# The bias term of a mixture of experts: routing weights normalised once, stacked as float16 parts, multiplied in float16

### What does this kernel compute?

```python
x = x + attention(layernorm(x))                 # 16 heads of 64, 1024 keys, then a norm
z = layernorm(x)
route_w = softmax(z @ Wr + br)                  # 8 experts
mask = one_hot(top_k(route_w, 2)).sum(-2)
routed = route_w * mask
routed = routed / routed.sum(axis=-1, keepdims=True)
h = relu(einsum('bsd,edh->ebsh', z, W1) + b1)   # hidden size 512
expert_out = einsum('ebsh,ehd->ebsd', h, W2) + b2
x = x + einsum('bse,ebsd->bsd', routed, expert_out)
```

### What was edited?

The softmax's division by the sum over all 8 experts is left out: the top two are taken from the exponentials, and their own sum alone divides them. The routing weights `rt` are rounded to float16, and a stack of 72 columns is built of them on VectorE: the rounded weights in columns 0 to 7, the remainder (float32 less rounded) in 32 to 39, the rounded weights again in 64 to 71, zeros between. `b2` is loaded three times, to rows 0, 32 and 64 of a cleared tile, and GpSimd makes of it a float16 stack, rounded in the first two places and its remainder in the third. Transposes and bias product are then float16. Stack building is at units 10 and 36, the transposes move from 13 and 45 to 14 and 46, the product from 15 and 47 to 16 and 48, its addition with it.

```diff
-ROUTING_REST, ROUTING_T, B2_TERM = (8, 35), (13, UNITS + 13), (15, UNITS + 15)
+ROUTING_REST, ROUTING_T, B2_TERM = (8, 35), (14, UNITS + 14), (16, UNITS + 16)
+HIGH_A, LOW_B, HIGH_C = 0, 32, 64
+STACK_ROWS = HIGH_C + EXPERTS
+ROUTING_STACK = HLAG + FC, 36
...
# the loads (SyncE's queue)
-            sp.dma_start(b2_sb[:], dram["b2"]).then_inc(s_small, 16)
+            sp.wait_ge(s_b2_clear, 1)
+            for r in (HIGH_A, LOW_B, HIGH_C):
+                sp.dma_start(b2_sb[r:r + EXPERTS, :], dram["b2"]).then_inc(s_small, 16)
...
# TensorE
             def transpose_routing(a):
-                pe.wait_ge(s_rt, a + 1)
+                pe.wait_ge(s_rt_stack, a + 1)
+                pe.wait_ge(s_ident16, 1)
                 for t in range(HT):
-                    ins = pe.transpose(psum[0:EXPERTS, 6, t * P:(t + 1) * P], rt[:, HT * a + t, :], ident[:])
+                    ins = pe.transpose(psum[0:STACK_ROWS, 6, t * P // 2:(t + 1) * P // 2].bitcast(F16),
+                                       rt_stack[:, HT * a + t, :], ident16[:])
                 ins.then_inc(s_rtt, 1)
 
             def b2_term(a):
                 pe.wait_ge(s_rts, a + 1)
+                pe.wait_ge(s_b2_low, 1)
                 for t in range(HT):
                     ins = pe.matmul(psum[:, 6, t * P:(t + 1) * P], rT[:, (HT * a + t) * P:(HT * a + t + 1) * P],
-                                    b2_sb[:], start=True, stop=True)
+                                    b2_stack[:], start=True, stop=True)
...
# GpSimd, in add_rows (attention step 55)
-                pool.wait_ge(s_small, 48)
+                pool.wait_ge(s_small, 80)
+                nc.gpsimd.tensor_copy(ident16[:], ident[:]).then_inc(s_ident16, 1)
+                nc.gpsimd.tensor_copy(b2_stack[:], b2_sb[:]).then_inc(s_b2_high, 1)
+                pool.wait_ge(s_ident16, 1)
+                pool.wait_ge(s_b2_high, 1)
+                c = slice(HIGH_C, HIGH_C + EXPERTS)
+                nc.gpsimd.tensor_tensor(b2_stack[c, :], b2_sb[c, :], b2_stack[c, :], ALU.subtract).then_inc(s_b2_low, 1)
+                pool.wait_ge(s_b2_low, 1)
...
# VectorE
+            nc.vector.memset(b2_sb[:], 0.0).then_inc(s_b2_clear, 1)
+            nc.vector.memset(rt_stack[:], 0.0).then_inc(s_stack_clear, 1)
...
             def routing(a):
...
-                link(nc.vector.reduce_sum(rs[:, 1, tt], ex[:, tt, :], AX.X))
-                link(nc.vector.reciprocal(rs[:, 2, tt], rs[:, 1, tt]))
-                link(nc.vector.tensor_tensor(pr[:, tt, :], ex[:, tt, :], rs[:, 2, tt].unsqueeze(2).to_broadcast(wide),
-                                             ALU.mult))
                 for t in tiles:
-                    ins = nc.vector.max(top[:, t, :], pr[:, t, :])
+                    ins = nc.vector.max(top[:, t, :], ex[:, t, :])
                 link(ins)
...
+            def routing_stack(a):
+                tt = slice(HT * a, HT * (a + 1))
+                dve.wait_ge(s_stack_clear, 1)
+                dve.wait_ge(s_rt, a + 1)
+                high = rt_stack[:, tt, HIGH_A:HIGH_A + EXPERTS]
+                nc.vector.tensor_copy(rt_stack[:, tt, HIGH_C:HIGH_C + EXPERTS], rt[:, tt, :])
+                nc.vector.tensor_copy(high, rt[:, tt, :]).then_inc(s_rt_high, 1)
+                dve.wait_ge(s_rt_high, a + 1)
+                nc.vector.tensor_tensor(rt_stack[:, tt, LOW_B:LOW_B + EXPERTS], rt[:, tt, :], high,
+                                        ALU.subtract).then_inc(s_rt_stack, 1)
...
                 if u >= HLAG + FC and (u - HLAG) % FC == 0:
                     add_expert((u - HLAG) // FC - 1)
+                if u in ROUTING_STACK:
+                    routing_stack(u // UNITS)
```

More of the change, by code:

```diff
@@ L210, in build_program @@
         psum = stack.enter_context(nc.psum_tensor("psum", [P, 8, 512], F32))
-        ident = sb("ident", [P, P], F32)
+        ident, ident16 = sb("ident", [P, P], F32), sb("ident16", [P, P], F16)
         xb = sb("xb", [P, KT, P], F32)
@@ L217, in build_program @@
         rows = sb("rows_sb", [P, ROWS], F32)
-        wr_sb, b2_sb = sb("wr_sb", [P, EXPERTS], F32), sb("b2_sb", [EXPERTS, P], F32)
+        wr_sb, b2_sb = sb("wr_sb", [P, EXPERTS], F32), sb("b2_sb", [STACK_ROWS, P], F32)
+        b2_stack = sb("b2_stack", [STACK_ROWS, P], F16)
         neg_half = sb("neg_half", [P, KT], F32)
@@ L246, in build_program @@
         x2_hi, x2_lo = sb("x2_hi", [P, QUERIES], F16), sb("x2_lo", [P, QUERIES], F16)
[L247 to L250, removed]
+        lg, lg2, ex, rest, wsel, rt = (sb(n, [P, QT, EXPERTS], F32)
+                                       for n in ("lg", "lg2", "ex", "rest", "wsel", "rt"))
+        top, rs = sb("top", [P, QT, 8], F32), sb("rs", [P, 2, QT], F32)
+        rt_stack, rT = sb("rt_stack", [P, QT, STACK_ROWS], F16), sb("rT", [STACK_ROWS, QUERIES], F16)
         h32, h_lo = sb("h32", [P, HBUF, HALF], F32), sb("h_lo", [P, HBUF, HALF], F16)
@@ L263, in build_program @@
         s_late = [sem(f"late_loaded{i}") for i in range(SLOTS_STAGE)]
+        s_ident16, s_b2_clear, s_b2_high, s_b2_low = (sem(n) for n in ("ident16_ready", "b2_cleared", "b2_hi_ready",
+                                                                       "b2_lo_ready"))
+        s_stack_clear, s_rt_high, s_rt_stack = (sem(n) for n in ("routing_stack_cleared", "routing_hi_ready",
+                                                                 "routing_stack_ready"))
         s_ident0, s_ident, s_half = sem("ident_cleared"), sem("ident_ready"), sem("neg_half_ready")
@@ L897, in routing_copy @@
                 act.wait_ge(s_rtt, a + 1)
-                nc.scalar.activation(rT[:, a * HALF:(a + 1) * HALF], psum[0:EXPERTS, 6, 0:HALF],
+                nc.scalar.activation(rT[:, a * HALF:(a + 1) * HALF], psum[0:STACK_ROWS, 6, 0:HALF // 2].bitcast(F16),
                                      ACT.Copy).then_inc(s_rts, 1)
@@ L1163, in attention_step @@
                     close_context(g - LAG)
-            dve.wait_ge(s_small, 48)
+            dve.wait_ge(s_small, 80)
             def attn_norm(a):
@@ L1225, in routing @@
             def routing(a):
-                tt = slice(HT * a, HT * (a + 1))
                 tiles = range(HT * a, HT * (a + 1))
-                wide = [P, HT, EXPERTS]
                 dve.wait_ge(s_le, a + 1)
-                link(nc.vector.reduce_sum(rs[:, 1, tt], ex[:, tt, :], AX.X))
-                link(nc.vector.reciprocal(rs[:, 2, tt], rs[:, 1, tt]))
-                link(nc.vector.tensor_tensor(pr[:, tt, :], ex[:, tt, :], rs[:, 2, tt].unsqueeze(2).to_broadcast(wide),
-                                             ALU.mult))
                 for t in tiles:
-                    ins = nc.vector.max(top[:, t, :], pr[:, t, :])
+                    ins = nc.vector.max(top[:, t, :], ex[:, t, :])
                 link(ins)
@@ L1244, in routing_rest @@
                     ins = nc.vector.match_replace(out=rest[:, t, :], in_to_replace=top[:, t, :],
-                                                  in_values=pr[:, t, :], imm_value=0.0)
+                                                  in_values=ex[:, t, :], imm_value=0.0)
                 link(ins)
[L1247 to L1250, removed]
+                link(nc.vector.tensor_tensor(wsel[:, tt, :], ex[:, tt, :], rest[:, tt, :], ALU.subtract))
+                link(nc.vector.reduce_sum(rs[:, 1, tt], wsel[:, tt, :], AX.X))
+                link(nc.vector.reciprocal(rs[:, 1, tt], rs[:, 1, tt]))
+                nc.vector.tensor_tensor(rt[:, tt, :], wsel[:, tt, :], rs[:, 1, tt].unsqueeze(2).to_broadcast(wide),
                                         ALU.mult).then_inc(s_rt, 1)
+            def routing_stack(a):
[8 more added lines that the diff above has]
+                                        ALU.subtract).then_inc(s_rt_stack, 1)
             def add_b2(a):
```

### Where does the old version spend its time?

The page is one execution under the profiler, slowest core; times in us unless marked ns, Lnnn a source line. Parts: engine busy times, 40 slices in busy tenths (PEclk is TensorE's granted clock), DMA queues, the critical chain, the costliest instruction groups (busy, mean ns, idle before and its releaser), DMA issues.

```text
span 235.6 us, 8452 instructions; the slowest of 8 cores (233.7 to 235.6 us)
## 1 busy us (share of the span) xinstructions
PE 227.1 (96%) x3050; PEld 168.0 (71%) x3050; DVE 176.1 (75%) x315; ACT 146.7 (62%) x223; POOL 173.2 (74%) x136
## 2 busy tenths in 40 slices
PE   6987999999999999999999999999999999999995
PEld 6922556656666755665676666788999899898994
DVE  2889569779788787878887899773878668766433
ACT  2376575585686666766756656576635576676671
POOL 5479789997486877577784968896963865867572
PEclk9999999999999999999999999999999999999999
DMA  4975753444508314360800530000000000000000
GB/s 123 262 211 129 168 126 78 181 100 105 181 5 192 119 74 107 96 179 15 190 4 4 123 82 3 0 3 3 3 3 3 6 1 3 3 0 28 3 0 25
DMA packets 11031, 17.31 MB, mean 73 GB/s; under 512 B 2024, under 2 KB 6128, under 8 KB 10992
## 3 DMA queue, kind: packets, MB, share of 16 engines
q1 hardware_dynamic: 10864, 16.76, 26.5%
q10 hardware_dynamic: 128, 0.02, 0.0%
HBM read 7.06 MB, written 0.26 MB: 31 GB/s over the span
## 4 chain that ended last, share of the span: by engine, by line
PE 89%; SPq 2%; ACT 2%; issue 2%; DMA 2%; DVE 1%; ACTq 0%; POOL 0%; DVEq 0%; POOLq 0%
PE psum L537 11%; PE psum L533 11%; PE psum L499 10%; PE psum L576 6%; PE psum L574 6%; PE psum L578 6%; PE psum L475 3%; PE psum L741 3%; PE psum L717 3%; PE psum L743 3%; PE psum L742 3%; PE psum L721 3%; PE psum L718 3%; PE psum L461 2%; DMA k_one<-k_nat 2%
## 5 line engine op out<-in xcount | busy, mean ns | idle before, releaser
L1017 POOL TENSOR_TENSOR probs_lo<-probs 128x1024 f16<-128x1024 f32 x48 | 97.9, 2048 | 31.4 <-ACT probs L871 30.3
L1101 DVE TENSOR_REDUCE mcol<-psum 128x1 f32<-128x1024 f32 x64 | 77.4, 1220 | 11.8 <-PE psum L499 11.5
L871 ACT ACTIVATE probs<-psum 128x1024 f32<-128x1024 f32 x64 | 65.5, 1025 | 31.2 <-PE psum L533 27.5
L574 PE MATMUL psum<-v_ext,probs 128*128 128x65 f16 x512 | 53.7, 192 | 0.0
L576 PE MATMUL psum<-v_ext,probs 128*128 128x64 f16 x512 | 53.7, 195 | 0.0
L578 PE MATMUL psum<-v_ext,probs_lo 128*128 128x65 f16 x512 | 53.5, 191 | 0.0
L574 PEld LDWEIGHTS psum<-v_ext,probs 128*128 128x128 bf16 x512 | 47.8, 97 | 5.7
L576 PEld LDWEIGHTS psum<-v_ext,probs 128*128 128x128 bf16 x512 | 47.6, 97 | 5.5
L578 PEld LDWEIGHTS psum<-v_ext,probs_lo 128*128 128x128 f16 x512 | 47.5, 99 | 0.0
L1035 POOL TENSOR_TENSOR h_lo<-h 128x256 f16<-128x256 f32 x48 | 31.0, 657 | 11.2 <-ACT h L909 10.1
L537 PE MATMUL psum<-q_both,k_stack 128*128 128x512 f16 (+1 forms) x160 | 38.1, 336 | 0.9 <-DMA k_one<-k_nat 0.8
(11 more groups left out here) (119 smaller groups left out, 425.7 us busy)
## 6 DMA issues: line engine op xcount, KB each, us to landing
stage<-late SPq DMA_DIRECT2D x9, 512.0 KB, 5.5
k_stack<-k_nat SPq DMA_DIRECT2D x32, 128.0 KB, 2.4
q_both<-q_nat SPq DMA_DIRECT2D x16, 128.0 KB, 2.5
k_one<-k_nat SPq DMA_DIRECT2D x16, 128.0 KB, 2.4
stage<-w_rest SPq DMA_DIRECT2D x3, 384.0 KB, 6.9
q_both<-q_nat SPq DMA_DIRECT2D x16, 64.0 KB, 2.1
xb<-x SPq DMA_DIRECT2D x2, 256.0 KB, 3.8
stage<-w_first SPq DMA_DIRECT2D x3, 128.0 KB, 4.5
```

The lines of the kernel that those rows point to most:

```text
L574: pe.matmul(o, ph, v[:, 0:HEAD + 1], start=(kt == 0 and t == 0), stop=False, skip_group_check=True)
L871: nc.scalar.activation(probs[:, g % RING, :], unit_banks(("scores", g)).rearrange("p a b -> p (a b)"), ACT.Exp, scale=SCALE).then_inc(s_ex ...
L1017: nc.gpsimd.tensor_tensor(probs_lo[:, g % RING, :], p, high_half(p), ALU.subtract).then_inc(s_lop, 1)
L1101: nc.vector.reduce_max(mcol[:, pair % 2, h, t:t + 1], unit_banks(("max", m)), AX.XY).then_inc(s_red, 1)
```

### How fast was the old version?

| | |
|---|---|
| median of 3 runs (lowest to highest) | 238.01 us (237.81 to 238.10) |
| the profiled execution, its time | 237.29 us |
| its span on the slowest core (all cores) | 235.6 us (233.7 to 235.6) |
| granted TensorE clock | 0.999 to 1.0 on every core |
| TensorE matmul busy | 227.1 us, 96% |
| VectorE, ScalarE, GpSimd busy | 176.1, 146.7, 173.2 us |
| TensorE's share of the chain that ended last | 89% |
| `probs_lo` on GpSimd, 128x1024 | 48 times, 2048 ns each |
| `h_lo` on GpSimd, 128x256 | 48 times, 657 ns each |
| second products (L741 to L743) | 3 x 128 |

### What was expected?

TensorE was taken to set the pace of the expert stage, with no other engine waited for. The sum was 238.0 less 1.5 saved plus 0.2 of waiting, 236.7 us, with a range of 236.0 to 237.7 us.

### What happened to the run time?

Faster: a run takes 0.65% less time than it did.

| | before | changed |
|---|---|---|
| median (lowest to highest) | 238.06 us (237.68 to 238.33) | 236.25 us (235.95 to 236.66) |
| ratio, 95% interval | | 0.9935 (0.9919 to 0.9950) |
| profiled execution, time | 237.29 us | 236.34 us |
| its span on the slowest core | 235.6 us | 234.8 us |
| expert stage, first to last start of a first product, all cores | 46.0 us | 45.0 us |

Now and then an execution is slow (one of before took 269.49 us); the medians here count such ones, a shift of at most 0.1 us, and the ratios and the range above leave them out. The change is 1.2 to 1.9 us faster by the interval. The traces show where 1.05 us of it is, the same on all eight cores: in the expert stage, which went from 46.02 to 44.97 us.

The account below looks back on a forecast made before the run.

Parts of the forecast that it names:

- TensorE's own list sets the stage, and the four pairs would save nearly 1.5 us.: Expert stage: two transpose pairs and two bias-product pairs on TensorE save 0.11 and 0.62 us, 0.73 us per half.
- As two float16 products each pair would cost about 0.11 us.: TensorE, expert stage: pairs of 128 columns cost about 0.11 us, estimated from 256 columns, instead of 0.22 and 0.73 us.
- A wait of 0.2 us, at the transposes of the first half.: First half: VectorE's stack ready about 194.3 us, up to 0.9 us later, transposes want it at 194.6; 0.2 us allowed.
- VectorE's three operations less and three more are even, and what it does counts only if TensorE waits for it; before the change TensorE waits for nobody.: Expert stage: VectorE loses three linked operations, 0.81 us, and gets three of like size; TensorE runs without gap or wait.
- In the second half nothing waits.: Second half of the expert stage: the distance is 10 units, so no wait is expected.
- The forecast's way to the other side: Around VectorE's routing, both halves: late stack delays hidden low parts; 1.2 us per half, 238.9 us; slower by over 0.2%: 0.07.
- GpSimd's operations and the two more loads are worth nothing.: Three small GpSimd operations follow work not wanted for some us; two added loads precede a queue pause; worth nothing.
- The time.: Whole kernel: 238.0 less 1.5 plus 0.2 gives 236.7 us; chance 0.80 of being faster by over 0.2%.

### Why the time was right, and which steps were not

The measured outcome, 236.25 us after 238.06 (0.65% faster), has one main cause: TensorE, which sets the pace of the expert stage, has 1.47 us less in its list there. The two bias products (routing weights times `b2`) take 0.12 us each beyond a plain unit of 0.66 us where they took 0.75, and the two pairs of transposes 0.11 where they took 0.22. Of the 1.47 us 0.60 is given back in a new wait for VectorE and 0.11 in the second half's logits, for a reason that no trace shows; 0.29 comes on top from a shorter VectorE list. So the stage went from 46.02 to 44.97 us, on every core.

- *TensorE's own list sets the stage, and the four pairs would save nearly 1.5 us.* Right in place and size: 0.10, 0.63, 0.11 and 0.63 us.
- *As two float16 products each pair would cost about 0.11 us.* Right, 0.11 to 0.12. But the forecast gave no reason for the old bias product's 0.73 us except its float32, and that is half of it. With the same 72 rows kept in float32 it cost 0.45 us per half, against 0.12 in float16 and 0.75 in float32 over 8 rows. So of the 0.63 us per half 0.30 is the shape and 0.33 the type; taken in the other order, by the float16 product over 8 rows at 0.32 us, 0.20 is the shape and 0.43 the type. The stack's 72 rows, meant for the three terms of the product, made it cheaper. For the transposes type and shape were not told apart.
- *A wait of 0.2 us, at the transposes of the first half.* Wrong in its place and size, and the step of the sum that failed. The stack was ready 0.6 us before they began. The wait came 8 units later, 0.60 us long, where the fifth expert takes the third's PSUM bank and VectorE's addition of the third must be done. The forecast followed VectorE's list to the new operations and stopped; it did not go on to the next thing that TensorE takes from it. Before the change TensorE and VectorE came to that point together, to 0.03 us. Now TensorE came 0.73 us earlier and VectorE 0.14. With two low parts moved from VectorE to GpSimd the wait was gone, the stage 44.3 us and the time 235.89 us where the kernel before took 237.77 beside it.
- *VectorE's three operations less and three more are even, and what it does counts only if TensorE waits for it; before the change TensorE waits for nobody.* The first two hold: its list is 0.14 us shorter at the third expert's addition. The last does not. In the second half TensorE stood 0.25 us for a low part behind the routing. With the division left out alone the kernel took 237.51 us against 237.77 (stage 45.7 us), mostly that wait.
- *In the second half nothing waits.* Right with both parts of the change together. With the division put back, so that VectorE had 0.7 us more to do ahead of the stack, TensorE waited 0.48 us there, and 0.4 and 0.8 us in the first half; the kernel took 237.70 us beside 237.77. The forecast's way to the other side was of this kind, a VectorE too full for TensorE in both halves, but through the hidden low parts; the traces show it through the stack itself and through the experts' additions that free PSUM banks. The two parts of the change are worth more together (1.05 us of the stage) than one by one: the division left out gains 0.34, the stack alone loses 0.10.
- *GpSimd's operations and the two more loads are worth nothing.* Nothing against it. The three operations took 0.29, 0.29 and 1.35 us in a stretch where only GpSimd itself waited for them. The loads were not tried alone.
- *The time.* 236.7 us was forecast, out of 1.5 less 0.2, a gain of 1.3. The stage gave 1.05. That this is so close is in part luck: the losses were 0.5 us larger than forecast, and 0.29 us of gain had not been thought of. The time itself fell by 1.8 us in the first comparison (1.2 to 1.9 by the interval) and by 1.1 when repeated (0.8 to 2.0). In the repetition the mean span of the cores fell by 1.0 us, as the stage did, so what the first comparison shows beyond that is not shown to belong to the change.

### What carries over to other kernels?

When the pacing engine gets shorter by some tenths, walk on through the other engines' lists to each buffer that it takes back from them, not only to the operations that were touched: where two engines meet within 0.03 us today, most of what the first one gains ahead of that point is lost there. A change that speeds one engine and one that unloads its neighbour should be priced together. And where a tiny contraction stands in a stream of full ones, look at the distance between its neighbours, not at its own duration, and try it over more rows, zeros among them: 72 for 8 made it cheaper here.

### What did the runs show of the hardware?

A contraction over 8 rows amid products over 128 rows is dearer than one over 72. For two products of 128 columns TensorE's stream grew by the following (units 16 and 48 less a plain unit, the same on all cores to 0.01 us):

| | 8 rows | 72 rows |
|---|---|---|
| float32 | 0.75 us | 0.45 us |
| float16 | 0.32 us | 0.12 us |

The first product of 8 rows begins 0.20 us (float32) or 0.21 us (float16) after the product ahead of it, where one of 72 rows begins after 0.11, and the full one behind it follows late as well, as here in float16:

```profile
196.13 0.27 PE L736 MATMUL psum<-x_lo,late_hi 128*128 128x256 f16 x1
196.34 0.28 PE L714 MATMUL psum<-b_stack,rT 8*128 8x128 f16 x2
196.55 0.23 PE L756 MATMUL psum<-late_hi,h 128*128 128x128 f16 x1
```

The Trainium skill, "TensorEngine Tiling (Array Packing)", section Key Properties, says that changing the tiling mode drains TensorE. If a product over 8 rows ran in such a mode and one over 72 rows did not, which that section doesn't say, TensorE would drain on the way in and on the way out. Two late starts with 8 rows and none with 72 would fit that; but no trace shows a mode, and the difference isn't the same in both types (0.30 and 0.20 us). The cause stays open, and so does the number of rows at which the price changes: only 8 and 72 were run.

Small operations on VectorE are uneven: the same 128x16 multiplication that makes the routing weights took 0.58 us in the first half of the kernel before, where it began at 192.96 us beside a GpSimd subtraction of 0.61 us that had begun at 192.89, and 0.18 us in the second half. The first cast to the stack took 0.17 us in the first half and 0.58 us in the second in the changed kernel, the latter beside three GpSimd subtractions on end (212.22 us on, 2.03 us in all). What decides it was not tested.
